# An FFN, a gated scan and an FFN on eight cores: token halves shifted by one, late second-half downs, exponentials mid-FFN

**Trace summary.** One profiled execution on the slowest core, in us unless ns is written; L12 is line 12 of the kernel. 1 busy time (PEld: TensorE's weight loads), 2 busy tenths in 40 slices (PEclk: granted clock), 3 DMA queues, 4 the chain that ended last, 5 costly groups with the idle time before them and its releaser, 6 DMA issues.

```text
span 125.3 us, 2365 instructions; the slowest of 8 cores (123.9 to 125.3 us)
## 1 busy us (share of the span) xinstructions
PE 116.8 (93%) x860; PEld 106.4 (85%) x860; DVE 85.5 (68%) x180; ACT 66.6 (53%) x124; POOL 44.5 (36%) x54
## 2 busy tenths in 40 slices
PE   5999999999999999998998996998899999999991
PEld 5889899999899999998987895675589888898990
DVE  0667899869786696658886999999377762440451
ACT  4466882596744864684675789805045323232320
POOL 4010000472516433444597367979000043033200
PEclk9999999999999999999999999999999999999999
DMA  3999997764688327992000000000000000000001
GB/s 90 198 256 265 318 326 191 186 173 160 165 285 240 103 59 203 260 347 98 5 0 0 0 0 5 3 0 3 0 0 0 5 0 0 0 0 0 5 0 42
DMA packets 4187, 12.50 MB, mean 100 GB/s; under 512 B 592, under 2 KB 1232, under 8 KB 4048
## 3 DMA queue, kind: packets, MB, share of 16 engines
q1 hardware_dynamic: 3888, 12.19, 33.8%
q10 hardware_dynamic: 288, 0.16, 0.4%
HBM read 12.22 MB, written 0.13 MB: 99 GB/s over the span
## 4 chain that ended last, share of the span: by engine, by line
PE 33%; issue 19%; DVE 15%; POOL 14%; DMA 8%; ACT 7%; SPq 1%; POOLq 0%; DVEq 0%
POOL sil L427 12%; DMA raw<-in_w 8%; PE G L1201 5%; PE U L1201 5%; PE Y L1136 4%; PE Y L1138 3%; PE Y L1137 3%; DVE w_lo L782 3%; PE G L1205 2%; PE U L1205 2%; DVE raw L1037 2%; PE T L1217 2%; ACT L506 2%; DVE turned_sb L833 2%; DVE stats L743 1%
## 5 line engine op out<-in xcount | busy, mean ns | idle before, releaser
L427 POOL TENSOR_TENSOR sil<-sil,cb 128x512 f32<-128x512 f32 (+1 forms) x11 | 16.6, 1517 | 37.2 <-ACT sil L561 22.2
L782 DVE TENSOR_TENSOR w_lo<-raw,w_hi 128x1024 fp32r<-128x1024 f32 (+2 forms) x21 | 22.9, 1102 | 0.9 <-ACT w_hi L553 0.8
L1136 PE MATMUL Y<-w_hi,turned_sb 128*128 128x256 f32 x75 | 21.9, 291 | 0.9 <-DVE w_lo L782 0.4
L1137 PE MATMUL Y<-w_hi,turned_sb 128*128 128x256 f32 x75 | 20.9, 279 | 0.0
L1138 PE MATMUL Y<-w_lo,turned_sb 128*128 128x256 f32 x75 | 20.9, 278 | 0.0
L553 ACT CAST w_hi<-raw 128x1024 fp32r<-128x1024 f32 (+2 forms) x20 | 19.1, 973 | 2.8 <-DMA raw<-in_w 2.8
L578 ACT CAST turned_sb<-T 128x512 fp32r<-128x512 f32 (+2 forms) x21 | 11.3, 539 | 10.5 <-PE T L1217 8.3
L1136 PEld LDWEIGHTS Y<-w_hi,turned_sb 128*128 128x128 f32 x75 | 14.1, 188 | 1.9 <-DVE turned_sb L833 1.0
L803 DVE TENSOR_TENSOR T<-sil,U 128x512 f32<-128x512 f32 (+1 forms) x14 | 8.9, 637 | 10.0 <-POOL sil L427 9.8
L427 POOL TENSOR_TENSOR sil<-sil,comb 128x512 f32<-128x512 f32 (+1 forms) x5 | 5.4, 1076 | 25.9 <-ACT sil L564 25.9
L561 ACT ACTIVATE sil<-G 128x512 f32<-128x512 f32 (+1 forms) x14 | 7.8, 555 | 12.7 <-PE G L1138 12.6
(11 more groups left out here) (203 smaller groups left out, 271.6 us busy)
## 6 DMA issues: line engine op xcount, KB each, us to landing
raw<-in_w SPq DMA_DIRECT2D x15, 512.0 KB, 5.1
aw<-in_aw SPq DMA_DIRECT2D x1, 1280.0 KB, 10.0
raw<-in_w SPq DMA_DIRECT2D x3, 384.0 KB, 7.1
raw<-in_w SPq DMA_DIRECT2D x3, 256.0 KB, 3.7
cst<-in_consts SPq DMA_DIRECT2D x1, 514.5 KB, 6.8
x<-in_x ACTq DMA_DIRECT2D x1, 128.0 KB, 3.4
x<-in_x SPq DMA_DIRECT2D x1, 128.0 KB, 3.2
power_t<-in_decay_rows SPq DMA_DIRECT2D x1, 128.0 KB, 6.7
```

Source lines behind the costliest of these rows:

```text
L427: nc.gpsimd.tensor_tensor(by, by, weight, ALU.mult).then_inc(scaled_done, 1)
L782: nc.vector.tensor_tensor(piece(w_lo, i), raw[:, i % RAW, 0:n], piece(w_hi, i).bitcast(F32), ALU.subtract).then_inc(lo_done, 1)
L1136: nc.tensor.matmul(out, m_h, w_h, start=first, stop=False)
L1137: nc.tensor.matmul(out, m_l, w_h, start=False, stop=False)
```

**Starting point.**

| what | us |
|---|---|
| time, median of 3 runs (lowest to highest) | 127.26 (127.21 to 127.53) |
| the profiled execution: its time, and its span on the slowest core | 127.42, 125.3 |
| TensorE busy, of the span | 116.8 (93%) |
| VectorE busy | 85.5 (68%) |
| ScalarE busy | 66.6 (53%) |
| GpSimd busy | 44.5 (36%) |
| TensorE's granted clock, all 40 slices | 9 tenths or more of full speed |

**Computes.**

```python
x = x + 0.5 * ffn(layernorm(x))        # 16 routed experts (6 per token), shared expert
x = x + attn(layernorm(x))
x = x + 0.5 * ffn(layernorm(x))

def attn(x):                           # x: [B, 256, 256]; 16 heads of 16
    xx = concat([x[:, 1:2], x[:, :-1]], axis=1) - x      # token before (token 0 takes token 1)
    r, k, v = ((x + xx * tm_r) @ Wr.T, (x + xx * tm_k) @ Wk.T, (x + xx * tm_v) @ Wv.T)
    g = sigmoid((x + xx * tm_g) @ Wg.T)
    w = exp(-exp(time_decay))
    # over the tokens:  o = r . (S + u * k v^T);  S = w * S + k v^T
    y = o * g @ Wo.T
    return layernorm(y) * ln_w + ln_b
```

**Patch.**

- The two halves of a core are shifted by one token: OWN now holds the token before the core's first and all of its own but the last; PRE holds its own last token in its last row. All but the last position of k and v then needs OWN alone; the last position is made with g, in small products, and copied into k and v.
- The down products of the last four steps (six tiles) are split: OWN's first, PRE's after them. OWN is added and normalised while PRE's run. Their inputs need two more slots, which lie in the space of the spread matrices.
- The spread matrices are therefore made by ScalarE after the last down, in four parts along the scan, in place of three within the FFN and one behind it.
- The exponentials of the decays and the powers move to ScalarE's queue behind step 8 of the FFN, between two table loads. Their constants and Wo are loaded in the middle of the weights.
- Small work moves: decay tile and row means into the FFN, half of a weight product to GpSimd and ScalarE; the own tokens are put back in order by two transfers within the chip.

```diff
+LATE_DOWN = STEPS_1 - 4
+IT_SLOT = [s % TR for s in range(LATE_DOWN)] + [TR, 0, TR + 1, 1] + [s % TR for s in range(STEPS_1, STEPS)]
+EARLY_LOADS, EXPS_AT = 9, 8
...
             for s in range(6, STEPS_1):
                 silu(s)
                 it_high(s - 1)
                 for i in pieces_in(s):
                     piece_high(i)
-                if SPREAD_AT <= s < SPREAD_AT + 3:
-                    spread_matrices(s - SPREAD_AT)
-            load_table(1, ACT.Exp)
+                if s == EXPS_AT:
+                    load_table(1, ACT.Exp)
+                    decays()
+                    token_powers()
+                    channel_powers()
+                    load_table(6, ACT.Silu)
             it_high(STEPS_1 - 1)
-            decays()
             load_table(2, ACT.Sqrt)
             norm_root(N_A0)
-            norm_root(N_A1)
-            spread_matrices(3)
             wait_all_split(act)
             act.wait_ge(h_turned, 3)
-            nc.scalar.copy(ha[:, :, P + 1:SEQ + 1], by_k(half(T[0], 0))).then_inc(ha_done, 1)
+            nc.scalar.copy(ha[:, :, P:SEQ], by_k(half(T[0], 0))).then_inc(ha_done, 1)
+            norm_root(N_A1)
+            spread_matrices(0)
...
             nc.scalar.copy(r_t[:], by_k(half(T[1], 0))).then_inc(r_out, 1)
-            load_table(6, ACT.Exp)
-            token_powers()
-
+            spread_matrices(1)
+            scale_prefix("v")
             act.wait_ge(xx_done, 1)
+            act.wait_ge(xx_last_done, 1)
...
-            channel_powers()
+            spread_matrices(2)
             load_table(3, ACT.Silu)
...
             nc.scalar.activation(g_t[:], by_k(half(Y[1], 0)), ACT.Tanh, scale=0.5).then_inc(g_out, 1)
+            spread_matrices(3)
...
-            for s in range(6, STEPS_1):
+            for s in range(6, STEPS_1 - 2):
                 gate_up(s, GATE)
                 gate_up(s, UP)
                 down(s - 2)
-            down(STEPS_1 - 2)
-            down(STEPS_1 - 1)
-            keep_clock(G[1], ident, WARM_NORM)
-            for t in (OWN, PRE):
-                turn_h(N_A0 + t, t, T[t], lambda bank, k: bank[:, k * P:(k + 1) * P])
+            for gu in (GATE, UP):
+                for s in (STEPS_1 - 2, STEPS_1 - 1):
+                    gate_up(s, gu)
+            for s in range(LATE_DOWN, STEPS_1):
+                down(s)
+            late_downs()
+            turn_h(N_A0, OWN, T[0], lambda bank, k: bank[:, k * P:(k + 1) * P])
...
             own_values_project(U[0], v_mm)
+            turn_h(N_A1, PRE, T[1], lambda bank, k: bank[:, k * P:(k + 1) * P])
             pe.wait_ge(xm_done, K)
             own_project("k", U[1], k_mm)
-            pe.wait_ge(spread_done, 4)
...
                 if b >= len(VB):
                     pe.wait_ge(scan_done, b - len(VB) + 1)
+                pe.wait_ge(spread_done, b // 2 + 1)
```

More of the change, by code:

```diff
@@ L204, in macaron, with it_part, slot_free @@
         turned_sb = sb("turned_sb", [P, 2, TR, WIDE], F32R)
-        it_hi, it_lo = turned_sb[:, 0], turned_sb[:, 1]
-        spread_sb = sb("spread_sb", [P, 3 * D // 4, P], F32R)
-        spread_parts = [spread_sb[:, i * D // 4:(i + 1) * D // 4] for i in range(3)]
+        spread_sb = sb("spread_sb", [P, 3 * D // 4 * P], F32R)
+        spread_parts = [spread_sb[:, g * D // 4 * P:(g + 1) * D // 4 * P].rearrange("p (j m) -> p j m", m=P) for g in range(3)]
         spread_parts.append(turned_sb[:, 0, 0, :].rearrange("p (j m) -> p j m", m=P))
         def spread(j):
-            part, at = divmod(j, D // 4)
-            return spread_parts[part][:, at, :]
+            return spread_parts[j % QUADS][:, j // QUADS, :]
+        def it_part(part, s):
+            slot = IT_SLOT[s]
+            if slot < TR:
+                return turned_sb[:, part, slot, 0:width(s)]
+            at, n = (0, WIDE) if slot == TR else (2 * WIDE, SEQ)
+            return spread_sb[:, at + part * n:at + part * n + width(s)]
+        def slot_free(engine, s):
+            same = [q for q in range(s) if IT_SLOT[q] == IT_SLOT[s]]
+            if same:
+                engine.wait_ge(down_done, same[-1] + 1)
+            if s == STEPS_1:
+                engine.wait_ge(pre_down_done, 1)
         eps = sb("eps", [P, 1])
@@ L427, in scale @@
                 nc.gpsimd.tensor_tensor(by, by, weight, ALU.mult).then_inc(scaled_done, 1)
-            for s in range(LATE[0] + 1, STEPS_1 - 1):
+            nc.gpsimd.tensor_scalar(lam[:], par("time_decay"), DECAY_MAX, None, ALU.min).then_inc(decay_cut, 1)
+            for s in range(LATE[0] + 1, STEPS_1):
                 scale(s)
[L431 to L436, removed]
+                if s == EXPS_AT - 2:
+                    pool.wait_ge(rows_loaded, 16)
+                    nc.gpsimd.tensor_scalar(power_t[:], power_t[:], DECAY_MAX, None, ALU.min).then_inc(decay_cut, 1)
+                if s == EXPS_AT + 2:
+                    pool.wait_ge(decay_done, 1)
+                    for k in range(K):
+                        part = decay_t[:, k::K, :]
+                        nc.gpsimd.tensor_scalar(part, part, decay[:, k:k + 1], None, ALU.mult).then_inc(dt_done, 1)
             pool.wait_ge(aw_loaded, 16)
@@ L445, in _ @@
             nc.gpsimd.tensor_tensor(v_this, w_v, v_last, ALU.subtract).then_inc(v_mixed_done, 1)
[L447 to L450, removed]
             nc.gpsimd.memset(ks[:, :, 0:1], 0.0).then_inc(pads_set, 1)
+            pool.wait_ge(prep_mean, K)
+            pool.wait_ge(inter_done, STEPS_1)
+            nc.gpsimd.tensor_scalar(wz[:, 1, :], wo[:, 1, :], prep_mv[:, 1, 0:1], None, ALU.subtract).then_inc(wz_step, 1)
+            pool.wait_ge(wz_step, 1)
+            pool.wait_ge(c_loaded, 16)
+            nc.gpsimd.tensor_tensor(wz[:, 1, :], wz[:, 1, :], ln_w, ALU.mult).then_inc(wz_step, 1)
+            pool.wait_ge(ha_first, 1)
+            pool.wait_ge(xm_done, K)
+            nc.gpsimd.tensor_tensor(xx[:, :, SEQ - 1:SEQ], ha[:, :, SEQ - 1:SEQ], ha[:, :, SEQ:SEQ + 1],
+                                    ALU.subtract).then_inc(xx_last_done, 1)
             pool.wait_ge(ha_pre, 1)
-            pool.wait_ge(ha_first, 1)
             nc.gpsimd.tensor_tensor(xx[:, :, 0:P], ha[:, :, 0:P], ha[:, :, 1:P + 1],
@@ L463, in _ @@
                                     ALU.add).then_inc(xm_pre_done, 1)
+            pool.wait_ge(xx_last_done, 1)
+            for i, m in enumerate("kv"):
+                nc.gpsimd.tensor_tensor(last_mix[:, i], xx[:, :, SEQ - 1], par(f"tm_{m}"), ALU.mult).then_inc(last_mixed, 1)
+            pool.wait_ge(last_mixed, 2)
+            for i in range(2):
+                nc.gpsimd.tensor_tensor(last_mix[:, i], last_mix[:, i], ha[:, :, SEQ], ALU.add).then_inc(last_mixed, 1)
             pool.wait_ge(r_out, 1)
@@ L632, in _, with spread_matrices @@
             piece_high(10)
[L633 to L640, removed]
+            def spread_matrices(g):
+                act.wait_ge(pre_down_done, 1)
+                nc.scalar.copy(spread_parts[g].rearrange("p j (i h) -> p j i h", h=HEADS),
+                               ident.rearrange("p (j h) -> p j h", h=HEADS)[:, g::QUADS].unsqueeze(2).broadcast_to(
+                                   [P, D // QUADS, D, HEADS])).then_inc(spread_done, 1)
             for s in range(6, STEPS_1):
@@ L703, in _ @@
             act.wait_ge(wo_mean, 1)
-            act.wait_ge(wz_made, K)
+            act.wait_ge(wz_made, 1)
+            act.wait_ge(wz_step, 2)
+            nc.scalar.activation(wz[:, 1, :], wz[:, 1, :], ACT.Copy, accum_out=wz_total[:, 1:2]).then_inc(wz_made, 1)
+            act.wait_ge(wz_made, 2)
+            nc.scalar.activation(neg_wz[:], wz_total[:], ACT.Copy, scale=-1.0 / C).then_inc(wz_mean, 1)
             for k in range(K):
@@ L710, in _ @@
             act.wait_ge(x_biased, 1)
+            act.wait_ge(xm_pre_done, 2)
+            act.wait_ge(last_mixed, 2)
+            nc.scalar.activation(x_mid, x_own, ACT.Copy, accum_out=x_total[:]).then_inc(x_summed, 1)
+            act.wait_ge(x_summed, 1)
+            nc.scalar.activation(neg_x[:], x_total[:], ACT.Copy, scale=-1.0 / C).then_inc(x_mean, 1)
             act.wait_ge(x_mean, 1)
-            act.wait_ge(xm_pre_done, 2)
-            nc.scalar.activation(x_mid, x[:, OWN, :], ACT.Identity, bias=neg_x[:, 0:1]).then_inc(x_mid_done, 1)
+            nc.scalar.activation(x_mid, x_own, ACT.Identity, bias=neg_x[:, 0:1]).then_inc(x_mid_done, 1)
             load_table(4, ACT.Sqrt)
@@ L924, in add_ffn @@
                     dve.wait_ge(down_done, last + 1)
-                nc.vector.scalar_tensor_tensor(out=dst, in0=half(Y[t], 0), scalar=0.5, in1=x[:, t, :],
-                                               op0=ALU.mult, op1=ALU.add).then_inc(ffn_added, 1)
+                nc.vector.scalar_tensor_tensor(out=dst, in0=half(Y[t], 0), scalar=0.5,
+                                               in1=x[:, t, :] if last < STEPS_1 else x_own, op0=ALU.mult,
+                                               op1=ALU.add).then_inc(ffn_added, 1)
```

(107 more changed lines are left out.)

133 lines of the change are left out of this document (66 added, 67 removed).

**Estimate beforehand.** TensorE was taken to set the pace in the first FFN, VectorE from the scan's first multiplication on. The terms +2.9 - 0.4 - 2.3 + 1.2 gave +1.4 us, so 128.7 us, within 127.0 to 130.2.

**After the run.** New time over old: 1.0595, so slower.

The changed kernel takes 135.55 us (median of 6 runs, 133.80 to 141.15) against 127.35 us before (127.03 to 127.53). The ratio is 1.0595, 95% interval 1.0536 to 1.0654, from the runs in which neither die as a whole was slower; single cores lost clock in these too (mean clock 0.949 to 1.000, spans 128.7 to 133.8 us), as they did in the profiled run.

The account below looks back on a forecast made before the run.

Parts of the forecast that it names:

- The table loads and exponentials in the middle of the FFN make TensorE wait 2.9 us at down 8, and it doesn't catch up.: First FFN, behind step 8: 5.1 us more on ScalarE delays silu 9 by 3.9 us; TensorE waits near 2.9 us.
- 0.4 us comes back at the end of the FFN.: End of the first FFN: about 0.4 us gained, since no table load stands before the last high weight part.
- The scan starts 2.3 us earlier against the end of the FFN.: FFN's end to scan: 18 late matmuls run beside the own tokens' chain, so the scan starts about 2.3 us earlier.
- 1.2 us of that is given back in the scan.: Within the scan: prefix mixes, g and spread matrices hang on ScalarE and GpSimd; 1.2 us of the earlier start is lost.
- The sum.: Whole kernel: +2.9 - 0.4 - 2.3 + 1.2 = +1.4 us, giving 128.7 us; chance of slower 0.67.
- a shorter wait: Faster case, down 8: TensorE's lead takes up most of ScalarE's delay, stall 0.7 us, not 2.9; chance of faster 0.20.
- a scan that keeps its early start: Faster case, scan: the early start is kept whole; with the 0.7 us stall 125.3 us; chance of faster 0.20.

**Why the prediction was wrong.**

The forecast was 128.7 us, +1.4; measured were 135.55 us, +8.2. Slower was right, and the wait given as the main reason was there. Most of the time lost was not in the sum. The steps, one by one:

- **The table loads and exponentials in the middle of the FFN make TensorE wait 2.9 us at down 8, and it doesn't catch up.** Right. The changed kernel waits 2.8 us there for the low weight part, on all eight cores, and on core 1, at full clock, the last down starts 2.81 us later than before. With the exponentials left out the wait is gone, and the last down of the full-clock cores starts at 63.1 to 64.8 us, in place of 66.1 to 67.1.
- **0.4 us comes back at the end of the FFN.** Not seen: the last down came 2.81 us later, the whole wait. The term is small, and full-clock cores of the kernel before differ by 1.4 us at this place.
- **The scan starts 2.3 us earlier against the end of the FFN.** Right, 2.25 us (5.44 us from the last down to the scan's first multiplication, in place of 7.69).
- **1.2 us of that is given back in the scan.** The place and the mechanism were right, the size was not: 3.16 us. The prediction spoke of the wait for g, but left out the last token's eight one-column products on TensorE, which take 1.84 us, more than the projection of g itself (1.16 us). Together with the wait for GpSimd (1.03 us) they hold back the spread for scan batch 4, and VectorE waits 2.63 us. With these products moved behind that spread its wait there was 0.86 us, and a new one of 1.2 us for the prefix's state stood behind it; with g moved too, in the kernel without the exponentials, 2.73 us came up one batch later. What would keep the early start whole was not found. The Trainium skill, "TensorE: Matmul & The Clock Gate", section "LDWEIGHTS (loading the stationary operand)", puts the time of a weight load at its columns over 1.2 GHz; for 16 loads of 128 columns that is an estimate of 1.7 us, and the 1.84 us for one-column and 1.90 us for 64-column products agree with it: here 64 times the columns cost next to nothing.
- **The sum.** This is the step that failed most: it was made wholly at full clock. Its +1.4 us compare with +4.0 on a core at full clock; 2.0 of the 2.6 us between them are the scan. The other 4 us or so are a term that the sum did not have at all: the clock that TensorE loses on some cores behind a wait. Behind the wait of 2.8 us the granted clock was 0.50 (1.2 GHz) for some 6 us on the slowest core, and once more behind the thin work around g. This core started its last down 3.36 us later than a full-clock core and took 1.86 us longer for the scan. Full-clock cores spanned 128.4 to 129.3 us, the slowest 133.7 at a mean clock of 0.949, and the slowest of eight cores sets the time. The kernel before showed 9 tenths or more of full clock in all 40 slices; that it could fall was not to be seen there.

**The main cause.** The exponentials and their two table loads in the middle of the FFN, by the wait that they make and by the clock that the wait then costs. With this part alone in the kernel before, that kernel took 133.03 us against 127.15, 5.9 us more, by a wait of 3.6 us; left out of the changed kernel, they took its ratio from 1.0595 to 1.0252, 4.4 us less. How much of it is clock was shown by filling the wait with eleven products of the identity matrix: the data came no earlier, full-clock cores stayed at 128.4 to 129.2 us, and the time fell to 132.70 us, from a ratio of 1.0595 to 1.0415, or 2.3 us. The second cause is the scan: the waits for GpSimd and TensorE's small products around g give back more than the early start, and on about half of the cores they cost the clock once more. With that place filled, in the kernel without exponentials, the stretch at 0.50 was gone on all eight cores at an unchanged wait of 2.63 us, and the ratio was 1.0125 in place of 1.0252; the two were measured in different sets of runs, so the size of this step is less sure than its sign. The parts don't add up exactly, as the slowest of eight cores isn't the same one from run to run.

The Trainium skill says in "TensorE: Matmul & The Clock Gate", section "Part 1: The HAM clock gate", that the throttled level is the default and activity releases it. The traces agree in part: the clock was 0.50 behind a stretch with 0.60 us of work in 3 us and 1.00 behind the same stretch once it was filled, but another core of the same run kept 1.00 behind 0.21 us of work in these 3 us.

The range, 127.0 to 130.2 us, was off for the same two reasons. It allowed for a shorter wait and for a scan that keeps its early start, not for a wait that costs the clock as well, nor for a scan that gives back more than the early start.

**What to carry to other kernels.**

Before a block of work goes into the queue of a helper engine, look for what stands behind it there and how much room that has: here 1.23 us of idle time and 0.2 us of slack for a weight part, against 5.1 us of work, could be read from the trace of the kernel before, and the wait of 2.9 us worked out from them came out at 2.8. When the sum gives the bottleneck TensorE a new wait of several microseconds, add a term for the granted clock, on the slowest of the cores, and test it by filling the wait with useless matmuls. When a stage that was paced by VectorE is to start earlier, list what TensorE, ScalarE and GpSimd must have done by each of its batches, small products included, and see whether that starts earlier too.

**What the runs showed of the hardware.**

- One wait of 2.8 us was followed by a fall of the clock on some cores and not on others in the same run of the changed kernel: all eight waited 2.8 us; cores 0 to 3 kept 1.00 there, cores 4 to 7 fell, core 7 to 0.50 until about 59 us. In the kernel before with only the exponentials moved the wait was 3.6 us and all eight fell.
- In the changed kernel without the exponentials TensorE was shown busy through 1.84 us of one-column matmuls, and stretches at a granted clock of 0.50 followed on five of eight cores; with 64 columns each and the wait in front filled, on none. Which of the two fillings did it was not taken apart.
- VectorE's low weight part of 1024 columns, 1.22 us in the kernel before at this place, took 1.74 us in the changed kernel and 2.25 us in the kernel before with only the exponentials moved, both times beside work of GpSimd. What slows it wasn't isolated, but it lengthened the wait that mattered.
- The granted clock also took a third value, 0.81, while TensorE was fully busy (25 matmuls in 3 us). In the kernel with TensorE kept working around g it was 0.81 between about 18 and 33 us on core 0, and for much the same time on the other seven. In the one with g moved behind the spread and the prefix's state, six cores had such a stretch and two a shorter one. In the other four kernels made for the experiments it was so on cores 0 to 3, and in the profiles of the kernel before and of the changed kernel on none. The mean clock of the kernel before was down to 0.975 to 0.978 on one die too when it was run beside these two kernels. The Trainium skill, "TensorE: Matmul & The Clock Gate", section "Part 1: The HAM clock gate", tells of a limiter at 13/16 of the clock for dense matmuls on three or more cores of a die, which holds while the load lasts; the value agrees, but here the granted clock was back at 1.00 from about 33 us on with TensorE as busy as before. What differed between the sets of runs is open.
